# Gated cross-attention layer: the order of the first slots is changed, half by half of the tokens

## The chip, the core and the metric

The kernel runs on one core of one Trainium2 chip. Its engines are PE (TensorE, matmuls, with PEld its weight loads), DVE (VectorE), ACT (ScalarE), POOL (GpSimd) and SP (SyncE, which here issues every DMA). Each engine takes its instructions strictly in its own order; semaphores tie the engines to each other. The metric is the device time of one execution in microseconds.

## The reference, cut to what matters

800 tokens (8 sequences of 100, width 1024), a context of which the first 100 rows per sequence can be seen under the causal mask, 16 heads of 64, and a feed-forward of width 4096 with quantised weights and activations:

```
x = x + tanh(g_xattn) * xattn(layernorm(x), ctx)
x = x + tanh(g_ffn)   * bitlinear(gelu(bitlinear(layernorm(x), w1)), w2)

xattn:     scores = q @ k^T / sqrt(64), masked where key index > query index
           softmax(scores) @ v, heads joined, @ Wout^T
bitlinear: xq = round(x * 127/max|x|)/..., wq = clip(round(w / mean|w|), -1, 1) * mean|w|
```

The mean of |w1| over the whole matrix is needed before the first weight of w1 can be rounded.

## The kernel before, in words

**Layout.** Activations are kept transposed, features on the partitions. The 800 tokens are two halves of 400 (four sequences each). Wq, Wkv and Wout are cut into 8 blocks of 128 output features, "columns" c = 0 to 7, of two heads each. Q and the output projection are made from a 16-bit high part and a 16-bit low part of both factors: each of the 8 parts of a product is three matmuls of 400 columns (`split_product`, L1257). So Q of one column and one half, a unit `(c, "Q", half)`, is 24 matmuls. The high part of a weight block comes from ACT (`split_hi`, L648), the low part from DVE (`split_lo`, L898), after a scale that needs the block's largest value: DVE reduces it (`largest`, L864), PE spreads it over the partitions (a unit `(c, "M", 0)`, L1280, or L1312 within the scores), DVE makes the scale (`scale`).

**The head.** x arrives by rows. LN1 takes its sums on DVE (`ln1_stats`, L930) and ACT (`ln1_sums`); the rows are normalised by DVE (L949, even rows) and POOL (L588, odd rows), a half at a time. PE turns each of 16 pieces (8 per half, `turn_x`, L1247, four transposes each) into a bank, ACT copies the high part out (`copy_xn`, L640), DVE makes the low part (`xn_low`, L956, here "a low"). Five banks take turns.

**The slots.** The attention is a software pipeline of 32 slots, one per group of one head and one half for a column; scores are made for two groups at a time, in even slots (`scores`, L1315 for the mask and L1321 for the heads). A table, `slot_units`, says which projections go with which slot. In its slot a group's scores are made; then come the row minima on DVE (L1038; scores are negated), the exponentials on ACT (L719), the reciprocal of the sums on DVE (L1030), the normalisation on POOL (L597), the transposes on PE (`turn_p`, L1331) and the product with V (`weigh_v`, L1344). The same slots carry the first pass over w1: tile k of 32 is loaded by SP (L472) and its |w1| sum taken in slot 2k // 5, the odd tiles by DVE (L976), the even ones by ACT (L684). Four buffers hold the tiles, so a load waits for the sum of the tile four before it. The second pass, which rounds w1, starts behind slot 14 on POOL (L561).

**What sets the order.** Nothing is scheduled by a program: each engine's block is written out, and an engine that waits holds up all that is behind it. SP loads Wq 2 when the low half of Wq 0 is done (their buffer is shared) and Wq 3 when that of Wq 1 is done; both loads stand ahead of the slot loop, and all tile loads from tile 4 on stand behind them (tile 4 in slot 1; Wkv 2 and tiles 5 to 7 in slot 2):

```
            load_wq(2)
            load_wq(3)
            for s in range(LAST_SLOT + 1):
```

V has a scale of its own: DVE reduces the context and Wv (`v_magnitudes`, L908), PE spreads both (unit `MAX_V`, L1277), DVE finishes it (`attn_scale`, L873 to L923).

Of the kernel before, what the change touches and what calls it, by code (L numbers as in the profile page):

```python
# [23 lines left out]
ALU = mybir.AluOpType  # L24
# [10 lines left out]
HB = B // 2  # L35
KC = H // P
# [28 lines left out]
def flamingo_layer(nc, x_tok, x_t, ctx_t, wq, wkv, wv, wout, w1, w2, g_attn, g_ffn, out_t):  # L65
    with ExitStack() as ctx:
# [6 lines left out]
        def sems(names):  # L73
# [56 lines left out]
        mask = region_m[0:S, :].bitcast(BF16).rearrange("p (b k) -> p b k", b=HB)  # L130
# [30 lines left out]
        ctx_in, g_in = (sem(n) for n in ("ctx_in", "g_in"))  # L161
# [10 lines left out]
        x_normed_pool, tr1_done, xn_hi, xn_lo = sems("x_normed_pool tr1_done xn_hi xn_lo")  # L172
# [28 lines left out]
        job_slot = {4 * (c - 2): c for c in range(2, KC)} | {9 + 2 * o: KC + o for o in range(KC)}  # L201
        slot_units = {-2: [(0, "K", 0), (0, "K", 1), (0, "V", 0), (0, "V", 1), (1, "K", 0), (1, "K", 1),
                           (1, "V", 0), (1, "V", 1), (0, "M", 0)],
                      -1: [(0, "Q", 0), (1, "M", 0), (0, "Q", 1)]}
        for c in range(1, KC):
            s = 4 * (c - 1)
            slot_units[s] = [(c, "K", 0), (c, "K", 1)] if c > 1 else []
            slot_units[s + 1] = [(c, "Q", 0)]
            slot_units[s + 2] = [(c, "Q", 1)]
            slot_units[s + 3] = [(c, "V", 0), (c, "V", 1)] if c > 1 else []  # L210
# [3 lines left out]
        slot_units[3] = [MAX_V] + slot_units[3]  # L214
# [5 lines left out]
        for c in range(1, KC):  # L220
# [29 lines left out]
        ORDER = [0, 1] + [job for s in sorted(peaks_at) for job in peaks_at[s]]  # L250
# [4 lines left out]
        SUMMED = [0, 2, 4]  # L255
        OWN = [slice(1, HB, 2), slice(HB + 1, B)]
        NSUMMED = [2, 3]

# [184 lines left out]
        def _(sp):  # L443
# [45 lines left out]
            load_wq(1)  # L489
            sp.dma_start(gates[:, 0:1], g_attn).then_inc(g_in, 16)  # L490
# [42 lines left out]
        def _(pool):  # L533
            pool.memset(ident[:], 0.0).then_inc(pool_own, 1)
            pool.memset(ident_b[:], 0.0).then_inc(pool_own, 1)
            pool.memset(mask, 0.0).then_inc(pool_own, 1)
# [3 lines left out]
            pool.wait_ge(pool_own, 5)  # L540
            for m in (ident, ident_b):
# [3 lines left out]
            pool.affine_select(out=mask, in_=mask, compare_op=ALU.is_ge, fill=BIG, base=0,  # L545
                               pattern=[[0, HB], [-1, S]], channel_multiplier=1).then_inc(consts_made, 1)
# [37 lines left out]
            def ln1_norm(half):  # L584

                pool.wait_ge(ln1_ready, half + 1)
                for b in range(half * HB + 1, (half + 1) * HB, 2):
                    nc.gpsimd.tensor_scalar(x_rows[:, b, :], x_rows[:, b, :], tiny[:, 2, b:b + 1], tiny[:, 6, b:b + 1],  # L588
                                            ALU.mult, ALU.add).then_inc(x_normed_pool, 1)
# [24 lines left out]
        def _(act):  # L614
# [20 lines left out]

            def copy_xn(m):
# [3 lines left out]
                nc.scalar.copy(xn_T[:, 0, c, half * HALF:(half + 1) * HALF], bank[3 + m % 5][:, 0:HALF])\  # L640
# [56 lines left out]
            ln1_sums(4)  # L697
# [12 lines left out]
            nc.scalar.activation(gt[:], gates[:], ACT.Tanh).then_inc(gate_done, 1)  # L710
            for s in range(NGROUP + 3):
# [126 lines left out]
        def _(dve):  # L838
# [21 lines left out]
            def largest(job):  # L860
# [6 lines left out]
                    .then_inc(peaks_made if job < 2 else diag_made, 1)  # L867
# [13 lines left out]
            def scale(job):  # L881
                g = wg[:, job:job + 1]
                if job < 2:
# [68 lines left out]
            def xn_low(m):  # L952
# [3 lines left out]
                nc.vector.tensor_tensor(xn_T[:, 1, c, t], bank[3 + m % 5][:, 0:HALF], xn_T[:, 0, c, t], ALU.subtract)\  # L956
# [40 lines left out]

            ctx_magnitude()
# [17 lines left out]
            split_lo(1)  # L1016
# [16 lines left out]
            for s in range(NGROUP):  # L1033
                for job in peaks_at.get(s, []):
                    peak(job, s)
                for g in (s, s + 1) if s % 2 == 0 else ():
# [528 lines left out]
```

## Time and profile before

| | |
|---|---|
| median of 3 runs | 463.17 us (462.88 to 463.76) |
| the profiled execution | 462.29 us, its span 460.4 us |
| busy | PE 431.1 us (94%), DVE 276.5 (60%), ACT 267.2 (58%), POOL 151.8 (33%) |
| mean granted TensorE clock | 0.981 of full |
| chain that ended last, by engine | PE 57%, DVE 15%, POOL 9%, ACT 7%, issue 6%, DMA 4% |

The shares are averages over stages with different limits. Three stages matter here. The head, to 50 us, in which PE has long idle stretches and part of which runs at half the clock; the first slots, from 50 to 75; and the slots behind them, to 222, after which the output projection and the feed-forward follow. In the views, a line number is that of the kernel; "out<-in" names the tiles; the bracket at the end of a timeline row gives the idle time ahead of it and what ended it.

### The profile page before, as it was taken

To read this page: it belongs to the slowest core of one execution; us is meant where nothing else is said; L and a number is where in the kernel's file an instruction comes from. 1 tells how busy PE (TensorE), PEld (TensorE's weight loads), DVE (VectorE), ACT (ScalarE), POOL (GpSimd) and SP (SyncE) were. 2 spreads that over 40 slices of the span, in tenths; PEclk is the share of its full clock that TensorE was granted. 3 is DMA by queue.
4 is the path that set the end of the run, shared out by engine and by line. 5 is a ranking of instruction groups with operands and counts; after the bars stand their busy time and mean duration, and the time that the engine had idled before them with its cause. 6 is when DMAs were issued, how large, how long until landed. Compare 5 with 4: busy or idle time off the path is not lost.

```text
span 460.4 us, 8059 instructions
## 1 busy us (share of the span) xinstructions
PE 431.1 (94%) x2948; PEld 265.6 (58%) x2948; DVE 276.5 (60%) x577; ACT 267.2 (58%) x596; POOL 151.8 (33%) x145
## 2 busy tenths in 40 slices
PE   5849989999999998898999999999979999999996
PEld 2636656776866675665566654544534466655553
DVE  1796786869797877732226626798876764112222
ACT  1844779786878999964578945578755640000000
POOL 1220012111476889510001021777657760000000
PEclk9976999999999999999999999999998999999999
DMA  8971398996288887897398441588897972010101
GB/s 231 245 292 46 136 329 291 345 357 237 66 327 301 300 296 264 275 353 258 112 362 275 165 138 47 181 212 266 177 237 208 248 118 76 35 53 37 38 37 38
DMA packets 51807, 92.18 MB, mean 200 GB/s; under 512 B 29720, under 2 KB 31768, under 8 KB 51640
## 3 DMA queue, kind: packets, MB, share of 16 engines
q1 hardware_dynamic: 51768, 91.67, 62.8%
q8 instruction: 24, 0.39, 0.3%
q14 instruction: 15, 0.12, 0.1%
HBM read 81.82 MB, written 3.28 MB: 185 GB/s over the span
## 4 chain that ended last, share of the span: by engine, by line
PE 57%; DVE 15%; POOL 9%; ACT 7%; issue 6%; DMA 4%; SPq 1%; ACTq 0%; POOLq 0%; DVEq 0%
PE pair L1257 21%; PE pair L1466 19%; PE pair L1429 7%; POOL region_i L561 6%; DMA region_w<-x_tok 3%; DVE region_w L970 2%; DVE h_part L1136 2%; POOL region_i L581 2%; PE bank L1344 2%; ACT region_aw L790 2%; PE pair L1289 2%; DMA stage<-w 2%; POOL region_q L597 1%; ACT region_w L672 1%; ACT region_q L719 1%
## 5 line engine op out<-in xcount | busy, mean ns | idle before, releaser
L561 POOL TENSOR_SCALAR region_i<-stage,wtot 128x1024 int16<-128x1024 f32 x64 | 78.9, 1243 | 49.0 <-DVE region_w L970 25.9
L1429 PE MATMUL pair<-region_w,region_q 128*128 128x512 fp8e4 (+1 forms) x448 | 89.5, 383 | 1.2 <-ACT region_aw L790 1.1
L1257 PE MATMUL pair<-region_x,region_w 128*128 128x400 f16 x384 | 71.0, 338 | 1.5 <-DVE region_w L898 1.5
L1257 PE MATMUL pair<-region_aw 128*128 128x400 f16 x384 | 66.8, 333 | 1.5 <-ACT region_h L659 1.5
L1429 PEld LDWEIGHTS pair<-region_w,region_q 128*128 128x128 bf16 (+1 forms) x448 | 39.4, 99 | 47.9 <-issue 2.5
L597 POOL TENSOR_TENSOR region_q<-region_q,srcp 100x400 f32<-100x400 f32 x32 | 29.8, 931 | 98.4 <-DVE srcp L1030 98.4
L1257 PEld LDWEIGHTS pair<-region_x,region_w 128*128 128x128 f16 x384 | 36.7, 99 | 29.7 <-issue 3.9
L1257 PEld LDWEIGHTS pair<-region_aw 128*128 128x128 f16 x384 | 37.2, 98 | 27.9 <-issue 1.7
L684 ACT ACTIVATE region_i<-stage 128x1024 bf16<-128x1024 f32 x45 | 47.9, 1065 | 5.4 <-DMA stage<-w 3.8
L1225 DVE TENSOR_TENSOR region_q<-pair,region_q 128x384 f32<-128x384 f32 (+1 forms) x16 | 9.2, 574 | 61.0 <-PE pair L1466 58.2
L1466 PE MATMUL pair<-region_aw,region_w 128*128 128x416 bf16 x256 | 45.2, 339 | 0.0
L1466 PE MATMUL pair<-region_h,region_w 128*128 128x384 bf16 x256 | 42.8, 326 | 0.0
L1136 DVE TENSOR_REDUCE h_part<-region_aw 128x1 f32<-128x1024 f32 x25 | 30.4, 1215 | 17.5 <-ACT region_aw L790 17.5
L672 ACT ACTIVATE region_w<-region_i 128x1024 fp8e4<-128x1024 int16 x37 | 38.8, 1080 | 1.6 <-POOL region_i L561 1.6
L1466 PEld LDWEIGHTS pair<-region_aw,region_w 128*128 128x128 fp8e4 x256 | 25.1, 98 | 19.9
L790 ACT ACTIVATE region_aw<-pair,row 128x1024 f32<-128x1024 f32 x25 | 27.8, 1112 | 14.5 <-PE pair L1429 14.5
L581 POOL TENSOR_SCALAR region_i<-region_aw,row 128x1024 int16<-128x1024 f32 x25 | 30.9, 1246 | 11.0 <-DVE row L1145 5.5
L719 ACT ACTIVATE region_q<-bank,least 100x100 f32<-100x100 f32 x84 | 28.3, 373 | 10.4 <-DVE least L1038 10.4
L1466 PEld LDWEIGHTS pair<-region_h,region_w 128*128 128x128 fp8e4 x256 | 24.9, 98 | 16.2 <-issue 0.4
L1283 PE MATMUL pair<-region_c,region_w 128*128 128x400 f32 x64 | 26.5, 557 | 7.4 <-DMA region_w<-wkv 5.7
L1289 PE MATMUL pair<-region_w,region_c 128*100 128x128 f32 x256 | 29.8, 275 | 0.5 <-ACT region_h L665 0.5
L1289 PEld LDWEIGHTS pair<-region_w,region_c 128*100 128x100 f32 x256 | 28.4, 167 | 2.3 <-ACT region_h L665 1.1
(166 smaller groups left out, 632.3 us busy)
## 6 DMA issues: line engine op xcount, KB each, us to landing
stage<-w SPq DMA_DIRECT2D x120, 512.0 KB, 4.7
region_w<-wq SPq DMA_DIRECT2D x8, 512.0 KB, 4.8
region_w<-wout SPq DMA_DIRECT2D x8, 512.0 KB, 4.5
region_x<-x_t SPq DMA_DIRECT2D x4, 800.0 KB, 7.3
region_w<-x_tok SPq DMA_DIRECT2D x8, 384.0 KB, 13.0
region_w<-wkv SPq DMA_DIRECT2D x8, 256.0 KB, 4.8
out_t<-region_q SPq DMA_DIRECT2D x8, 208.0 KB, 1.9
out_t<-region_q SPq DMA_DIRECT2D x8, 192.0 KB, 1.9
```

Of the source, the lines that this page charges most:

```text
L561: nc.gpsimd.tensor_scalar(wint[:, int_slot(t), :], stage_tile(n), wtot[:, p // 2, 2:3], 0.0, ALU.mult, ALU.add).then_inc(w_int, 1)
L581: nc.gpsimd.tensor_scalar(hint[:, c % 2], h_rows[:, t % 2, c, :], row[:, 8, t:t + 1], 0.0, ALU.mult, ALU.add).then_inc(h_int, 1)
L597: nc.gpsimd.tensor_tensor(sm[:, g % NSM], sm[:, g % NSM], srcp[:, g % 2, :].to_broadcast([S, HB, S]), ALU.mult).then_inc(normed, 1)
L672: nc.scalar.activation(quantised_tile(t), wint[:, int_slot(t), :].rearrange("p (k m) -> p k m", k=KC), ACT.Sign, saturate=False).then_inc( ...
L684: nc.scalar.activation(wint[:, 0, :].bitcast(BF16), stage_tile(n), ACT.Abs, accum_out=wsum[:, p // 2, i:i + 1]).then_inc(abs_done, 1)
L719: last = nc.scalar.activation(sm[:, s % NSM, b, :], score_bank(s)[0:S, b * S:(b + 1) * S], ACT.Exp, bias=least[:, s % 4, b:b + 1], scale=-1.0,
L790: nc.scalar.activation(h_rows[:, t % 2, c, :], pair[i % 2][:, :], ACT.Gelu, scale=row[:, 6, t:t + 1])\
L1136: last = nc.vector.tensor_reduce(h_part[:, t % 2, c:c + 1], h_rows[:, t % 2, c, :], AX.X, ALU.max, apply_absolute_value=True)
L1257: last = nc.tensor.matmul(out, wk[a], xk[b], start=(k == first and n == 0), stop=(k == final and n == 2))
L1289: last = nc.tensor.matmul(out[0:S, b * P:(b + 1) * P], ctx_sb[:, k, n * S:(n + 1) * S], w[:, LC + k, :], start=(k == 0), stop=(k == LC - 1))
L1429: last = nc.tensor.matmul(out[g * REST:g * REST + w, :], x, w1_q[:, j:j + 4, kk, :], start=(kk == 0), stop=(kk == KC - 1))
L1466: last = nc.tensor.matmul(bank[(2 + u) % 4][:, 0:(CUT, WIDE)[half]], w2_q[:, o, kk, :], hq[half][:, kk, :], start=(kk == 0), stop=(kk == F ...
```

## The change

Half 0 is taken through its lows, its Q and its first scores before half 1's LN1 is finished. Half 1's eight pieces are turned after the first scores, over three banks (5, 6, 7, since banks 3 and 4 then hold scores); Q of half 1 and M 1 go to slot 1, Q of column 1 to slots 2 and 3, M 2 to slot 2, MAX_V and the end of V's scale from slot 3 to slot 4, V's magnitudes on DVE from slot 2 to slot 3. In LN1 DVE keeps its rows, POOL keeps one row of each half and ACT takes one. The mask becomes a product over 50 rows: for each half of the keys a matrix of steps (50 rows, one query per column) times a diagonal of large numbers, and a second copy on partitions 64 to 113, brought there by a DMA, serves the second head.

```diff
@@ slots
-        job_slot = {4 * (c - 2): c for c in range(2, KC)} | {9 + 2 * o: KC + o for o in range(KC)}
+        NFIRST = 3
+        job_slot = {4 * (c - 2): c for c in range(NFIRST, KC)} | {9 + 2 * o: KC + o for o in range(KC)}
 ...
-                      -1: [(0, "Q", 0), (1, "M", 0), (0, "Q", 1)]}
+                      -1: [(0, "Q", 0)], 1: [(0, "Q", 1), (1, "M", 0)], 2: [(1, "Q", 0), (2, "M", 0)],
+                      3: [(1, "Q", 1)]}
...
-        slot_units[3] = [MAX_V] + slot_units[3]
+        slot_units[4] = [MAX_V] + slot_units[4]
...
-        for c in range(1, KC):
+        for c in range(3, KC):
             s = 4 * (c - 1)
             part_of_q[s, (c, "Q", 0)] = range(2)
...
+        NORM_POOL, NORM_ACT = (1, 5), (3, 7)
+        def x_bank(m):
+            return bank[3 + m % 5 if m < KC else 5 + (m - KC) % 3]
@@ SP
             load_wq(1)
+            sp.wait_ge(consts_made, 6)
+            sp.dma_start(mask[HD:HD + SH, :], mask[0:SH, :]).then_inc(mask_in, 16)
@@ ACT
+            def ln1_norm(half):
+                act.wait_ge(ln1_ready, half + 1)
+                b = NORM_ACT[half]
+                nc.scalar.activation(x_rows[:, b, :], x_rows[:, b, :], ACT.Identity, bias=tiny[:, 6, b:b + 1],
+                                     scale=tiny[:, 2, b:b + 1]).then_inc(x_normed_act, 1)
...
             for m in range(3):
                 copy_xn(m)
+            split_hi(0)
+            for m in range(3, 5):
+                copy_xn(m)
+            ln1_sums(4)
+            for m in range(5, KC):
+                copy_xn(m)
             ln1_root(1)
-            split_hi(0)
-            for m in range(3, 2 * KC):
+            ln1_norm(1)
+            copy_unit(0, "Q", 0)
+            for m in range(KC, 2 * KC):
                 copy_xn(m)
-            copy_unit(0, "Q", 0)
-            split_hi(1)
-            copy_unit(0, "Q", 1)
...
+                if s == 1:
+                    split_hi(1)
+                if s == 3:
+                    split_hi(2)
@@ DVE
+            scale(0)
+            for m in range(3):
+                xn_low(m)
             ln1_stats(6)
-            scale(0)
+            for m in range(3, 5):
+                xn_low(m)
+            split_lo(0)
             ln1_stats(7)
             ln1_norm(1)
-            for m in range(4):
+            for m in range(5, KC):
                 xn_low(m)
-            split_lo(0)
-            for m in range(4, 2 * KC):
+            for g in range(2):
+                minima(g)
+            for m in range(KC, 2 * KC):
                 xn_low(m)
             largest(1)
-            scale(1)
-            split_lo(1)
...
+                if s == 1:
+                    scale(1)
+                    largest(2)
+                    split_lo(1)
...
                 if s == 3:
+                    scale(2)
+                if s == 4:
                     attn_scale()
+                    split_lo(2)
...
-                if s == 2:
+                if s == 3:
                     v_magnitudes()
@@ PE
-                for h in range(2):
-                    nc.tensor.matmul(score_bank(2 * q + h)[0:S, 0:HALF], ident_b[0:S, 0:S],
-                                     mask.rearrange("p b k -> p (b k)"), start=True, stop=False)
+                for r in range(2):
+                    for h in range(2):
+                        masked = score_bank(2 * q + h)[0:S, 0:HALF].rearrange("p (b k) -> p b k", b=HB)
+                        rows = slice(HD * h, HD * h + SH)
+                        nc.tensor.matmul(masked[:, :, r * SH:(r + 1) * SH], mask_rows[rows, r, :], mask_keys[rows],
+                                         start=(r == 0), stop=False)
...
-            for m in range(KC + 4):
+            for m in range(2, KC):
                 turn_x(m)
-            for n in range(4):
-                project(0, "Q", 0, range(n, n + 1))
-                turn_x(KC + 4 + n)
-            project(0, "Q", 0, range(4, KC))
-            project(0, "Q", 1, range(4))
-            project(1, "M", 0)
-            project(0, "Q", 1, range(4, KC))
+            for part in (range(5), range(5, KC)):
+                project(0, "Q", 0, part)
             for s in range(NGROUP + 3):
                 if s < NGROUP and s % 2 == 0:
                     scores(s // 2)
+                if s == 0:
+                    for m in range(KC, 2 * KC):
+                        turn_x(m)
```

On PE, at the end of the head, stood before (L1247 are the transposes of x, L1257 the matmuls of Q, L1280 a spread of a peak, L1315 the mask):

```order
L1257 MATMUL pair<-region_x,region_w 128x400 x3
L1247 MATMUL bank<-ident,region_w 128x100 x4
L1257 MATMUL pair<-region_x,region_w 128x400 x3
L1247 MATMUL pair<-ident,region_w 128x100 x4
L1257 MATMUL pair<-region_x,region_w 128x400 x24
L1280 MATMUL pair<-region_d 128x128
L1257 MATMUL pair<-region_x,region_w 128x400 x12
L1315 MATMUL pair<-region_m,ident_b 100x400
```

All transposes were behind PE when the mask of the first scores came, and so were Q of both halves (48 matmuls) and M 1. In the change stands (L1297 transposes, L1307 Q, L1371 mask, L1377 the first scores, L1330 M 1):

```order
L1307 MATMUL pair<-region_x,region_w 128x400 x24
L1371 MATMUL pair<-region_m 100x4x50
L1371 MATMUL bank<-region_m 100x4x50
...
L1377 MATMUL bank<-region_h 100x100
L1297 MATMUL bank<-ident,region_w 128x100 x32
L1307 MATMUL pair<-region_x,region_w 128x400 x24
L1330 MATMUL pair<-region_d 128x128
L1371 MATMUL bank<-region_m 100x4x50
```

The scores came ahead of 32 transposes, 24 matmuls of Q and M 1.

On DVE, from the minima of slot 2 on, stood before (L976 are |w1| sums, here those of tiles 5 and 7; L886 to L893 the scale of Wq 2, L908 and L911 V's magnitudes, L873 the start of V's scale):

```order
L1038 TENSOR_REDUCE least<-pair 100x4
L1030 RECIPROCAL srcp<-ssum 100x4
L886 TENSOR_SCALAR wg<-wg 128x1
L891 TENSOR_SCALAR wi<-wg 128x1
L893 RECIPROCAL ws<-wg 128x1
L908 TENSOR_REDUCE wm<-region_aw 128x1
L911 TENSOR_SCALAR region_d<-ident,wm 128x128 x2
L976 TENSOR_REDUCE wsum<-stage 128x1 x2
L1030 RECIPROCAL srcp<-ssum 100x4
L873 TENSOR_REDUCE wg<-pair 128x2
```

In the change (L1008 the sums, L905 to L925 the scale of Wq 2, L940 and L943 V's magnitudes, L1033 minima):

```order
L1033 TENSOR_REDUCE least<-pair 100x4
L1073 RECIPROCAL srcp<-ssum 100x4
L1008 TENSOR_REDUCE wsum<-stage 128x1 x2
L1073 RECIPROCAL srcp<-ssum 100x4
L905 TENSOR_REDUCE wg<-pair 128x1
L923 TENSOR_SCALAR wi<-wg 128x1
L925 RECIPROCAL ws<-wg 128x1
L940 TENSOR_REDUCE wm<-region_aw 128x1
L943 TENSOR_SCALAR region_d<-ident,wm 128x128 x2
L1008 TENSOR_REDUCE wsum<-stage 128x1
L1033 TENSOR_REDUCE least<-bank 100x4 x2
```

The sums of tiles 5 and 7 stood behind the scale of Wq 2 and V's magnitudes and now stand ahead of them; the sum of tile 9 and the minima of slot 4, which stood behind V's scale, now stand ahead of it.

## Rows read from the trace of the kernel before

**Rows 1.** Busy time by stretch: stretch, length, busy of each engine (count), clock, DMA.

```profile
75.00:148.00 73.00, 73.00 (x634) 52.79 (x633) 59.59 (x131) 57.88 (x181) 27.40 (x26) 1.00 0.77 274
28.00:31.00 3.00, 0.00 (x0) 0.00 (x0) 2.52 (x12) 2.02 (x4) 1.06 (x1) 0.50 1.04 423
41.50:42.00 0.50, 0.50 (x7) 0.43 (x6) 0.21 (x1) 0.02 (x1) 0.00 (x0) 1.00 0.04 16
170.00:195.00 25.00, 21.89 (x194) 14.88 (x192) 19.42 (x31) 23.73 (x67) 20.13 (x17) 1.00 0.83 270
```

**Rows 2.** Chain of waits, 67 to 88 us: start, length, what.

```profile
67.38 1.18 PE pair L1257 x6
...
69.74 3.66 PE pair L1257 x21
...
75.04 3.66 PE pair L1257 x21
...
79.05 0.84 PE bank L1344 x16
...
85.11 2.88 PE pair L1283 x8
```

**Rows 3.** Timeline of DVE, 57 to 69 us: start, length, instruction, idle before.

```profile
57.82 2.27 DVE L908 TENSOR_REDUCE wm<-region_aw 128x1 f32<-128x2048 f32 x1
...
60.52 1.21 DVE L976 TENSOR_REDUCE wsum<-stage 128x1 f32<-128x1024 f32 x1
62.96 1.22 DVE L976 TENSOR_REDUCE wsum<-stage 128x1 f32<-128x1024 f32 x1 [1.23 <-DMA stage<-w]
...
64.19 0.40 DVE L873 TENSOR_REDUCE wg<-pair 128x2 f32<-128x256 f32 x1
...
65.96 1.28 DVE L898 SCALAR_TENSOR_TENSOR region_w<-region_w,ws 128x1024 f16<-128x1024 f32 x1
...
68.28 1.05 DVE L1038 TENSOR_REDUCE least<-bank 100x4 f32<-100x400 f32 x2
```

**Rows 4.** Timeline of DVE in the head, 22 to 42 us.

```profile
22.77 1.27 DVE L930 BATCH_NORM_STATS2 bn<-region_w 100x6 f32<-100x512 f32 x2
...
24.32 1.29 DVE L930 BATCH_NORM_STATS2 bn<-region_w 100x6 f32<-100x512 f32 x2
...
27.90 0.17 DVE L938 TENSOR_SCALAR tiny<-mv 100x3 f32<-100x3 f32 x1
...
29.75 1.53 DVE L949 TENSOR_SCALAR region_w<-region_w,tiny 100x1024 f32<-100x1024 f32 x2
...
31.20 0.57 DVE L956 TENSOR_TENSOR region_x<-pair,region_x 128x400 f16<-128x400 f32 x1
...
33.12 1.32 DVE L898 SCALAR_TENSOR_TENSOR region_w<-region_w,ws 128x1024 f16<-128x1024 f32 x1
...
41.13 0.57 DVE L956 TENSOR_TENSOR region_x<-bank,region_x 128x400 f16<-128x400 f32 x1 [1.09 <-ACT region_x L640]
```

**Rows 5.** Timeline of ACT and DVE around the low half of Wq 1.

```profile
47.53 1.15 ACT L648 ACTIVATE region_w<-region_w,ws 128x1024 f16<-128x1024 f32 x1 [2.08 <-DVE ws L893]
...
48.72 1.28 DVE L898 SCALAR_TENSOR_TENSOR region_w<-region_w,ws 128x1024 f16<-128x1024 f32 x1 [1.22 <-ACT region_w L648]
...
49.59 1.28 ACT L710 ACT_TABLE_LOAD   x1
...
54.58 0.33 ACT L719 ACTIVATE region_q<-bank,least 100x100 f32<-100x100 f32 x1
...
55.86 0.60 ACT L659 ACTIVATE region_h<-pair,wi 128x400 f32<-128x400 f32 x1
```

**Rows 6.** Chain of waits in the scores of slot 6, from the first mask matmul.

```profile
73.80 0.19 PE pair L1315
...
74.42 0.01 PE bank L1321
```

**Rows 7.** Timeline of SP: the issue of tile 4.

```profile
53.46 0.33 SPq L472 DMA_DIRECT2D stage<-w  x1
```

More of the change, by code:

```diff
@@ L219, in flamingo_layer @@
         part_of_q = {}
-        for c in range(1, KC):
+        for c in range(3, KC):
             s = 4 * (c - 1)
@@ L246, in projected @@
             e.wait_ge(proj_done, NUMBER[unit] + 1)
-        ORDER = [0, 1] + [job for s in sorted(peaks_at) for job in peaks_at[s]]
+        ORDER = list(range(NFIRST)) + [job for s in sorted(peaks_at) for job in peaks_at[s]]
         AT = {job: n for n, job in enumerate(ORDER)}
@@ L543, in _ @@
                                    pattern=[[-1, P]], channel_multiplier=1).then_inc(consts_made, 1)
-            pool.affine_select(out=mask, in_=mask, compare_op=ALU.is_ge, fill=BIG, base=0,
-                               pattern=[[0, HB], [-1, S]], channel_multiplier=1).then_inc(consts_made, 1)
+            for r in range(2):
+                rows = mask_rows[0:HD, r]
+                pool.affine_select(out=rows, in_=rows, compare_op=ALU.is_ge, fill=0.0, base=r * SH - 1,
+                                   pattern=[[-1, S]], channel_multiplier=1).then_inc(consts_made, 1)
+            keys = mask_keys[0:HD].rearrange("p (b k) -> p b k", b=HB)
+            pool.affine_select(out=keys, in_=keys, compare_op=ALU.not_equal, fill=BIG, base=0,
+                               pattern=[[0, HB], [-1, SH]], channel_multiplier=1).then_inc(consts_made, 1)
             def round_tile(n):
@@ L586, in ln1_norm @@
                 pool.wait_ge(ln1_ready, half + 1)
-                for b in range(half * HB + 1, (half + 1) * HB, 2):
-                    nc.gpsimd.tensor_scalar(x_rows[:, b, :], x_rows[:, b, :], tiny[:, 2, b:b + 1], tiny[:, 6, b:b + 1],
-                                            ALU.mult, ALU.add).then_inc(x_normed_pool, 1)
+                b = NORM_POOL[half]
+                nc.gpsimd.tensor_scalar(x_rows[:, b, :], x_rows[:, b, :], tiny[:, 2, b:b + 1], tiny[:, 6, b:b + 1],
+                                        ALU.mult, ALU.add).then_inc(x_normed_pool, 1)
             ln1_norm(0)
@@ L639, in copy_xn @@
                 act.wait_ge(tr1_done, m + 1)
-                nc.scalar.copy(xn_T[:, 0, c, half * HALF:(half + 1) * HALF], bank[3 + m % 5][:, 0:HALF])\
+                nc.scalar.copy(xn_T[:, 0, c, half * HALF:(half + 1) * HALF], x_bank(m)[:, 0:HALF])\
                     .then_inc(xn_hi, 1)
@@ L996, in finish_scale, with minima @@
                     .then_inc(scale_done, 1)
+            def minima(g):
+                dve.wait_ge(scores_done, g + 1)
+                nc.vector.tensor_reduce(least[:, g % 4, :],
+                                        score_bank(g)[0:S, 0:HALF].rearrange("p (b k) -> p b k", b=HB),
+                                        AX.X, ALU.min).then_inc(min_done, 1)
             ctx_magnitude()
@@ L1035, in _ @@
                     peak(job, s)
-                for g in (s, s + 1) if s % 2 == 0 else ():
-                    dve.wait_ge(scores_done, g + 1)
-                    nc.vector.tensor_reduce(least[:, g % 4, :],
-                                            score_bank(g)[0:S, 0:HALF].rearrange("p (b k) -> p b k", b=HB),
-                                            AX.X, ALU.min).then_inc(min_done, 1)
+                for g in (s, s + 1) if s and s % 2 == 0 else ():
+                    minima(g)
                 if s:
                     invert_sums(s - 1)
+                if s == 1:
+                    scale(1)
+                    largest(2)
+                    split_lo(1)
                 for t in tiles_rounded(s - 1):
@@ L1242, in turn_x @@
                     pe.wait_ge(x_normed, HB // 2 * (half + 1))
-                    pe.wait_ge(x_normed_pool, HB // 2 * (half + 1))
-                if m >= 5:
+                    pe.wait_ge(x_normed_pool, half + 1)
+                    pe.wait_ge(x_normed_act, half + 1)
+                if 5 <= m < KC:
                     pe.wait_ge(xn_lo, m - 4)
+                if m >= KC:
+                    pe.wait_ge(xn_lo, max(KC, m - 2))
                 for b in range(HB):
-                    last = nc.tensor.transpose(bank[3 + m % 5][:, b * S:(b + 1) * S],
+                    last = nc.tensor.transpose(x_bank(m)[:, b * S:(b + 1) * S],
                                                x_rows[:, half * HB + b, c * P:(c + 1) * P], ident[0:S, 0:S])
```

38 lines of the change are left out of this document (25 added, 13 removed).

## The prediction

> **What bounds the kernel now.** I read first the busy shares of stretches, then the chain of waits, then the timeline of each engine around the slots that the change touches. In the stretches the reader is to see that PE is busy for 73.00 of the 73.00 us from 75 to 148, at the full clock: there every microsecond by which PE starts later is paid at the end, and every one it is spared is won [rows 1]. So I price the change by one anchor: the moment at which PE weighs V for groups 2 and 3 (in slot 6), 79.05 us in the chain [rows 2]. Ahead of it PE is not dense. What held it there is seen on DVE: the |w1| sum of tile 7 waits until 62.96 us for its DMA, and behind it in the queue stand the scale of V (64.19) and the low half of Wq 2 (65.96), for which Q of column 2 waits until 67.38 [rows 2, 3]. So two things decide: when SP's tile loads start, and what stands on DVE between tile 7's sum and Q of column 2.
>
> **The change part by part.** The sum is made in the times of the profiled execution (462.29 us around its span of 460.4; the median of the runs, 463.17, is 0.9 above it); the difference is then put on the median.
>
> The head on DVE. Up to 22.77 us, where the statistics of row 5 begin, DVE does what it did. Then follow: one row of statistics (1.55, 22.77 to 24.32), two more with the scale of Wq 0 (3.58, 24.32 to 27.90, so the scale is 0.48), five lows (0.48 each: four take 31.20 to 33.12), the low half of Wq 0 (1.3), the small steps of LN1 (1.85, to 29.75), two norms (1.45, to 31.20), lows 5 to 7 (1.53) [rows 4]. 22.77 + 1.55 + 3.58 + 2.4 + 1.3 + 1.85 + 1.45 + 1.53 = 36.4 us. Q of half 0 does its first five parts ahead of that; the last three (nine matmuls at 0.174, from 3.66 for 21 [rows 2]) end at 38.0. The copy (0.60 and some 0.15 of handing over [rows 5]) and the first scores (1.24: from the first mask, 73.80, to 75.04 [rows 2, 6]) end at 40.0. Dealing LN1's rows to three engines only lets the transposes of half 0 start sooner; DVE sets these times anyway.
>
> Half 1. Its transposes now stand behind those scores and turn over three banks. The first low comes 1.1 us after the scores (the wait of 1.09 for transpose and cast ahead of one low), and eight lows at 0.57 end at 45.7 [rows 4]. Q of half 1 takes 24 matmuls, 4.2 us, and ends at 49.9. Before, not only this Q but also the low half of Wq 1 was done by 50.0 (48.72 + 1.28 [rows 5]): the time won at the first scores is spent again, on transposes that nothing covers.
>
> The low half of Wq 1. It needs M 1, which now stands behind that Q on PE, and ACT's high half. ACT's last cast ends near 45.1; table load, tanh, four exponentials and two abs tiles take 4.99 (49.59 to 54.58), four exponentials more 1.28 (to 55.86), the copy of Q 0.60, the high half 1.15, and DVE's low half 1.28 [rows 5]: 54.4 us, against 50.0. That is the earliest; were Q of half 1 at half the clock throughout, it would be 4.2 later, 58.6. I take 54.5, since all these rows are at the full clock.
>
> What is queued behind it. SP loads Wq 3 only after that low half, and all tile loads from tile 4 on stand behind this load in SP's queue. Before, Wq 3 went at 50 and tile 4 at 53.46, when ACT had freed a buffer; now the buffers are free early and the queue stands at Wq 3. From tile 4's issue to tile 7's sum it took 62.96 - 53.46 = 9.5 us [rows 3, 7]. Now tile 4 is issued at 54.9, and Wq 3 (0.52 MB, 1.24 us at the 423 GB/s of the fastest stretch [rows 1]) goes along; with its 0.4 us of head start that adds 0.8. Tile 7 lands at 65.2. Bounds: all 2.88 MB (Wq 3, four tiles and half as much of Wkv) at 423 GB/s, 54.9 + 6.8 = 61.7; and the old 9.5 stretched by the bytes (2.88 against 2.36 MB) behind the late low half, 59.0 + 11.6 = 70.6.
>
> What stands behind tile 7's sum. Before: the scale of V and the low half of Wq 2. Now also the scale of Wq 2 and the magnitudes of V (slot 3 in place of 2), tile 9's sum and two minima, because the low half went to slot 4. From the landing: sum and reciprocal 1.23, scale 0.48, magnitudes of V 2.70 (57.82 to 60.52), tile 9's sum 1.21, minima 1.05, scale of V 1.77 (64.19 to 65.96), low half 1.28, handing over 0.14 [rows 3, 4]: 9.9 us in place of 4.4. Q of column 2 starts at 75.1. PE, which comes to MAX_V at about 65 (two Q, two turns and a score block after 54.6), waits there until the magnitudes are made, 69.6: 4.6 us. K of column 2, a turn and a weighing then fit into the rest of the gap. So from Q of column 2 to the anchor it needs 79.05 - 67.38, less turn and weighing (1.18, 68.56 to 69.74) and 0.18 of masks, 10.3 us [rows 2]. The anchor comes at 85.4, 6.3 us later.
>
> Masks. Two matmuls of 400 columns (0.19 us for the first, 0.36 together) become four of 200 on two halves of the rows. The scores on these two halves start 0.01 apart [rows 6], so I take them two at a time: 0.18 won for two groups. One after another they would win nothing; if weight loads set the pace they might lose 0.1. Twelve such pairs come behind the anchor, five of them before 148 where PE is dense, the others where other engines may cover it. All of them are worth 2.2, half of them 1.1; I take 1.6. The mask's DMA and its selects lie long ahead of their first use.
>
> Sum: +6.3 - 1.6 = +4.7, 467.0 by the profiled execution, **467.9** on the median.
>
> **The rivals.**
>
> Faster: the tiles are there when DVE asks. The place is tile 7's sum. PE would then run from Q of column 1 (54.6) without a wait: two Q 8.4, two turns 0.7, a score block 1.1, MAX_V and K 3.2 (K: 2.88 [rows 2]), turn and weighing 1.2; Q of column 2 at 69.2, the anchor at 79.5, +0.4, and with all masks won, -2.2, 461.4. It begins to win where tile 7 lands before 60.5 (79.05 + 1.6 - 10.3 - 9.9). For it: tiles 0 to 2 are summed early, so several loads can go at once. Against it: 2.88 MB from 54.9 to 60.5 is over 510 GB/s, where rows 1 reach 423. The Trainium skill ("DMA: Bandwidth & Descriptors", section "Where 436 GB/s comes from") has the HBM side bind a load at about 358 GB/s; by that estimate tile 7 lands no earlier than 62.9. The trace has been above that figure for three microseconds, so its 423 stands as the bound here.
>
> Slower still: the clock. From 28 to 31 PE did nothing and the granted clock was 0.50 (1.2 GHz); it was back at 1.00 (2.4 GHz) only at 41.5, ten microseconds after the lows that PE had waited for (31.20) [rows 1, 4]. If it falls in the new wait, MAX_V, K, turn and weighing (4.4) take up to 4.4 more, of which 1.1 lie in the wait for the low half: +3.3, 471.2. For it: the wait of 4.6 is longer than the idle stretch shown. Against it: PE is dense up to that wait, and the rows show one fall, not how soon one comes. The Trainium skill ("TensorE: Matmul & The Clock Gate", section "HAM oscillation — how this bites in real kernels") describes this, a wait that lowers the clock so that the next piece starts slow. By that rule this rival would be the likeliest, at 471.2; one fall in the trace agrees, and I leave it second.
>
> No change: the 4.7 us are given back behind 148, where PE does wait (21.89 busy of 25.00 from 170 to 195 [rows 1]). For it: rounding on POOL and ACT sets the pace there, not PE. Against it: that stage begins when all |w1| sums are in, and these come later by the same shift. 463.2.
>
> **How the numbers follow.** My forecast 0.55, the clock 0.25 (471.2), faster 0.12 (461.4), no change 0.08. The likeliest case alone runs from 463.8 (tile 7 at 61.7, all masks won) to 471.9 (low half of Wq 1 at 58.6, the loads as taken). The range goes from the no-change case to over the clock's, 463.0 to 472.0, and leaves out the faster case and the worst of the late ones. About 0.2%, 0.9 us, is what the runs can tell from no change: faster 0.12, within it 0.09, slower 0.79.
>
> **What would show it.** In the profile after: first scores ending near 40, half 1's eight transposes behind them; Wq 1's low half ending at 54 to 55, the load of Wq 3 right behind it and tile 4 right behind that; DVE waiting for tile 7 until about 65; PE waiting four to five us for the magnitudes of V; the anchor near 85, and the same shift at 148; masks in pairs, 0.18 us for two groups. I am wrong if tile 7 is there when its sum comes, if PE has no wait of over 2 us at MAX_V, or if the shift of the anchor is gone at 148.

## The result, and the profile after

The changed kernel takes 467.37 us (median of 7 runs, 465.18 to 474.0); the kernel before, run beside it on the same chip, 462.33 (461.83 to 463.76). The ratio is 1.0096 (95% interval 1.0068 to 1.0123): slower by 4.4 us, 3.1 to 5.7. The ratios here and below leave disturbed runs out and so need not be the quotient of the medians. The profiled execution took 467.37 us around a span of 465.6; before it was 462.29 around 460.4.

Busy time by stretch of the changed kernel (stretch, length, busy of each engine with its count of instructions, granted clock, DMA share, GB/s), which answers to [rows 1]:

```profile
28.00:31.00 3.00, 0.84 (x3) 0.44 (x4) 3.00 (x5) 2.54 (x6) 0.00 (x0) 0.67 1.03 418
45.70:51.50 5.80, 5.77 (x25) 2.93 (x25) 2.79 (x6) 5.57 (x22) 0.85 (x1) 0.71 0.01 3
55.30:61.10 5.80, 5.71 (x24) 2.92 (x25) 2.12 (x4) 0.98 (x2) 0.85 (x1) 0.71 0.83 283
66.80:69.50 2.70, 0.31 (x8) 0.14 (x4) 2.67 (x4) 2.54 (x4) 0.42 (x1) 1.00 0.89 325
69.60:74.40 4.80, 4.80 (x10) 2.63 (x11) 4.63 (x12) 1.91 (x9) 0.85 (x1) 0.64 0.45 136
75.00:148.00 73.00, 72.93 (x660) 52.54 (x661) 58.59 (x133) 56.85 (x181) 24.28 (x23) 1.00 0.74 266
```

PE is again dense from 75 to 148. Behind the head's own stretch at 0.67 (28 to 31) stand three stretches at a clock of 0.64 to 0.71, and one, 66.8 to 69.5, in which PE does next to nothing. SP's timeline answers to [rows 7]:

```profile
30.08 25.52 SPq L457 DMA_DIRECT2D region_w<-wq  x2
55.65 0.43 SPq L482 DMA_DIRECT2D stage<-w  x1
```

The first row is the loads of Wq 2 and Wq 3 together: the second of them ends the row at 55.60, and tile 4 goes out right behind it, 2.2 us later than before. DVE's timeline answers to [rows 3, 5]:

```profile
53.97 1.28 DVE L930 SCALAR_TENSOR_TENSOR region_w<-region_w,ws 128x1024 f16<-128x1024 f32 x1
...
62.43 1.22 DVE L1008 TENSOR_REDUCE wsum<-stage 128x1 f32<-128x1024 f32 x1 [5.00 <-DMA stage<-w]
64.99 1.22 DVE L1008 TENSOR_REDUCE wsum<-stage 128x1 f32<-128x1024 f32 x1 [1.34 <-DMA stage<-w]
...
66.65 2.27 DVE L940 TENSOR_REDUCE wm<-region_aw 128x1 f32<-128x2048 f32 x1
68.95 0.48 DVE L943 TENSOR_SCALAR region_d<-ident,wm 128x128 f32<-128x128 f32 x2
...
73.29 1.28 DVE L930 SCALAR_TENSOR_TENSOR region_w<-region_w,ws 128x1024 f16<-128x1024 f32 x1
```

The low half of Wq 1 (53.97) is done at 55.25. DVE then waits 5.00 and 1.34 us for tiles 5 and 7, and only behind tile 7 come the magnitudes of V (66.65, 68.95) and the low half of Wq 2 (73.29). PE's timeline shows who waits for them:

```profile
36.51 1.68 PE L1307 MATMUL pair<-region_x,region_w 128*128 128x400 f16 x9 [1.20 <-DVE region_x L988]
38.88 0.28 PE L1371 MATMUL pair<-region_m 50*100 50x200 bf16 x1 [0.68 <-ACT region_h L683]
38.88 0.28 PE L1371 MATMUL bank<-region_m 50*100 50x200 bf16 x1
...
39.89 1.25 PE L1297 MATMUL bank<-ident,region_w 100*128 100x100 f32 x12
...
45.73 5.90 PE L1307 MATMUL pair<-region_x,region_w 128*128 128x400 f16 x24 [1.28 <-DVE region_x L988]
...
55.39 5.90 PE L1307 MATMUL pair<-region_x,region_w 128*128 128x400 f16 x24 [2.00 <-DVE region_w L930]
...
61.53 4.23 PE L1307 MATMUL pair<-region_x,region_w 128*128 128x400 f16 x24
...
69.58 0.80 PE L1327 MATMUL pair<-region_d,ones 128*128 128x256 f32 x2 [2.46 <-DVE region_d L943]
70.17 4.46 PE L1333 MATMUL pair<-region_c,region_w 128*128 128x400 f32 x8
...
75.74 4.23 PE L1307 MATMUL pair<-region_x,region_w 128*128 128x400 f16 x24
```

The same 24 matmuls take 5.90 us at 45.73 and 55.39, and 4.23 at 61.53 and 75.74, so the first two units ran partly at the lower level of the clock (1.2 GHz in place of 2.4); K takes 4.46 behind the wait at MAX_V, 2.88 before [rows 2]. The chain of waits carries the shift on; the first row is the anchor (start, length, what):

```profile
85.90 0.84 PE bank L1400 x16
96.01 0.84 PE bank L1400 x16
105.92 0.84 PE bank L1400 x16
116.32 0.84 PE bank L1400 x16
126.45 0.86 PE bank L1400 x16
210.31 0.86 PE bank L1400 x16
...
274.27 4.08 PE pair L1307 x24
```

and the same weighings in the chain of the kernel before, behind the anchor at 79.05 [rows 2]:

```profile
89.36 0.84 PE bank L1344 x16
...
99.50 0.84 PE bank L1344 x16
109.90 0.84 PE bank L1344 x16
120.26 0.86 PE bank L1344 x16
203.85 0.86 PE bank L1344 x16
...
267.81 4.08 PE pair L1257 x24
```

Row by row the changed kernel is later by 6.85, 6.65, 6.42, 6.42, 6.19, then 6.46 and 6.46 us. The spans differ by 5.2: the last 1.25 us very likely come from a piece of the kernel before that was slow in that one profile, 345 to 350 us at a clock of 0.66, where the changed kernel shows 1.00 from 345 to 365:

```profile
345.00:350.00 5.00, 4.51 (x14) 1.78 (x15) 3.73 (x3) 3.70 (x5) 5.00 (x5) 0.66 0.44 150
```

### The profile page after: what moved, and what is told of

Read it like the earlier page. It is cut to its first block, busy times and chain, and to the rows that moved or that the text cites. A ratio compares the mean times of both kernels' runs of the same rounds, so it can differ in the third digit from the quotient of the medians.

```text
span 465.6 us, 8123 instructions
## 1 busy us (share of the span) xinstructions
PE 431.5 (93%) x2979; PEld 264.3 (57%) x2979; DVE 278.4 (60%) x576; ACT 269.4 (58%) x598; POOL 150.6 (32%) x146
## 4 chain that ended last, share of the span: by engine, by line
PE 54%; DVE 14%; POOL 9%; issue 7%; ACT 7%; DMA 7%; SPq 1%; ACTq 0%; POOLq 0%; DVEq 0%
PE pair L1307 20%; PE pair L1522 19%; POOL region_i L579 6%; DMA stage<-w 4%; PE pair L1485 4%; PE pair L1333 3%; DVE h_part L1183 2%; DVE region_w L1002 2%; PE bank L1400 2%; ACT region_aw L822 2%; POOL region_i L599 2%; PE pair L1339 2%; POOL region_q L615 1%; DMA region_aw<-region_c 1%; DVE region_x L988 1%
## 5 line engine op out<-in xcount | busy, mean ns | idle before, releaser
L1485 PE MATMUL pair<-region_w,region_q 128*128 128x512 fp8e4 (+1 forms) x448 | 88.1, 379 | 1.7 <-ACT region_aw L822 1.7
L1307 PE MATMUL pair<-region_x,region_w 128*128 128x400 f16 x384 | 74.7, 352 | 7.7 <-DVE region_w L930 5.2
L1307 PE MATMUL pair<-region_aw 128*128 128x400 f16 x384 | 66.8, 333 | 1.5 <-ACT region_h L683 1.5
L1307 PEld LDWEIGHTS pair<-region_x,region_w 128*128 128x128 f16 x384 | 37.9, 102 | 40.3 <-issue 16.4
L1307 PEld LDWEIGHTS pair<-region_aw 128*128 128x128 f16 x384 | 37.2, 98 | 27.9 <-issue 1.7
L1333 PE MATMUL pair<-region_c,region_w 128*128 128x400 f32 x64 | 28.3, 587 | 8.4 <-DMA region_w<-wkv 5.9
L1002 DVE TENSOR_SCALAR region_w<-region_i 128x1024 fp8e4<-128x1024 int16 x27 | 27.2, 1008 | 6.6 <-POOL region_i L579 6.5
```

What stands on the lines that cost most here:

```text
L1002: nc.vector.tensor_scalar(quantised_tile(t), wint[:, int_slot(t), :].rearrange("p (k m) -> p k m", k=KC), 1.0, -1.0, ALU.min, ALU.max, sat ...
L1307: last = nc.tensor.matmul(out, wk[a], xk[b], start=(k == first and n == 0), stop=(k == final and n == 2))
L1333: last = nc.tensor.matmul(out[:, 0:HALF], w[:, k, :], ctx_sb[:, k, t], start=(k == 0), stop=(k == LC - 1))
L1485: last = nc.tensor.matmul(out[g * REST:g * REST + w, :], x, w1_q[:, j:j + 4, kk, :], start=(kk == 0), stop=(kk == KC - 1))
```

## The experiments

Two places are followed in each profile: the start of Q of column 2, and the weighings that stand at 120.26 and 203.85 in the kernel before, with the interval between them (83.59 there, 83.86 in the changed kernel). Each experiment has a short name, e1 to e10. One profile is one execution, and the heads of these profiles differ in the clock, so times of a profile are compared with that in mind.

**Tiles ahead of Wq 3 (e1).** The wait for tiles 4 to 7 should come from SP's queue.

```
-            load_wq(3)          # ahead of the tile loads of slot 2
+                if s == 2:      # behind them
+                    load_wq(3)
```

> The changed kernel, but SP loads Wq 3 behind the tiles of slot 2 (4 to 7) and not ahead of them. My theory (SP's queue stands at Wq 3 until the low half of Wq 1 is done, so tile 7 comes late and PE waits for V's magnitudes): tile 4 is issued near 49 us in place of 55.65, tile 7's sum starts near 61 in place of 65.0, PE's wait of 2.5 us at MAX_V is gone, Q of column 2 starts near 71.6 in place of 75.8, and the time falls by about 4 us against the changed kernel (about 467), to 463, a ratio to the kernel before of 1.001. Rival 1 (half-clock stretches on PE alone make it late): Q of column 2 is not earlier than 74.5 and the time stays within 1 us of the changed kernel. Rival 2 (DMA bandwidth, not the queue): tile 7 lands where it did, 65, and nothing is won.

464.40 us, ratio 1.0052 (1.0022 to 1.0083): about 2 us of the 4.4 come back (the two intervals, 1.0022 to 1.0083 and 1.0068 to 1.0123, overlap a little). Tile 4 goes out at 47.95. On PE the change is as the theory had it:

```profile
44.83 4.22 PE L1308 MATMUL pair<-region_x,region_w 128*128 128x400 f16 x24 [1.28 <-DVE region_x L989]
...
53.46 4.22 PE L1308 MATMUL pair<-region_x,region_w 128*128 128x400 f16 x24 [1.37 <-DVE region_w L931]
...
63.43 0.70 PE L1328 MATMUL pair<-region_d,ones 128*128 128x256 f32 x2
63.97 2.85 PE L1334 MATMUL pair<-region_c,region_w 128*128 128x400 f32 x8
68.08 2.19 PE L1308 MATMUL pair<-region_x,region_w 128*128 128x400 f16 x12
```

No wait at MAX_V, K at full speed, Q of column 2 at 68.08 in place of 75.74. Some 3.6 us of these 7.7 are not the edit's: in this profile Q of half 1 started 0.9 earlier and ran at full clock, 4.22 behind the same wait of 1.28 us that was followed by 5.90 in the changed kernel. In e5 below, which has the same order of loads and a slow head like the changed kernel's, Q of column 2 starts at 71.66. At 119.19 the kernel is 1.07 us ahead of the kernel before; at 205.22 it is 1.37 behind it. So the queue behind Wq 3 caused the wait, and a second loss lies behind 120 us. It is taken up below.

**V ahead of the tile sums (e2).** The scale of Wq 2 and the magnitudes of V are put into DVE's slot 2, ahead of the sums of tiles 5 and 7.

```
-                if s == 3:
+                if s == 2:
                     scale(2)
+                    v_magnitudes()
...
-                if s == 3:
-                    v_magnitudes()
```

> The changed kernel, but DVE makes the scale of Wq 2 and V's magnitudes in slot 2, ahead of the sums of tiles 5 and 7 (SP as in the change). My theory (what counts is what stands on DVE behind tile 7's sum): PE's wait at MAX_V is gone, tile 7's sum starts near 66 to 67, Q of column 2 starts near 72.5 in place of 75.8, and the time falls by 3 us against the changed kernel, to about 464, ratio 1.003. Rival (the order on DVE does not count, since DVE catches up): within 1 us of the changed kernel, ratio 1.008 to 1.010.

467.13 us of 6 runs, ratio 1.011 (1.0058 to 1.0162): no gain that can be told, though the profiled run's span was 462.9. MAX_V no longer waits, but the wait goes to the next user of DVE's queue:

```profile
45.60 4.22 PE L1306 MATMUL pair<-region_x,region_w 128*128 128x400 f16 x24 [1.28 <-DVE region_x L988]
...
64.20 0.70 PE L1326 MATMUL pair<-region_d,ones 128*128 128x256 f32 x2
64.74 2.85 PE L1332 MATMUL pair<-region_c,region_w 128*128 128x400 f32 x8
...
71.83 5.90 PE L1306 MATMUL pair<-region_x,region_w 128*128 128x400 f16 x24 [3.06 <-DVE region_w L930]
```

PE waits 3.06 us for the low half of Wq 2, and then runs Q at the low clock, 5.90. The size that I expected (-3) failed: moving one reader of DVE's queue ahead leaves the other behind the tiles. The first row is Q of half 1: up to there this kernel is the changed kernel, the wait of 1.28 is the same, and yet it ran at full clock. So the low clock at that place belongs to the execution, not to the order of the instructions alone; e1 and e2 show 4.22 there, the changed kernel, e5, e7 and e8 5.67 to 5.90.

**M 1 in the middle of Q of half 1** (e3), with the two halves of Wq 1 put ahead of what stood before them.

```
+                    project(0, "Q", 1, range(4))
+                    project(1, "M", 0)
+                    project(0, "Q", 1, range(4, KC))
...
```

> The changed kernel, but M 1 stands in the middle of Q of half 1 on PE, ACT makes the high half of Wq 1 ahead of the exponentials of slot 1, and DVE its low half ahead of the peak of Wq 2. My theory (the low half of Wq 1 is what lets SP go on): it ends near 53 in place of 55.25, tile 7's sum starts near 63 in place of 65, and the time falls by 2 us against the changed kernel, to about 465, ratio 1.005. Rival (it is the transposes and half 1's lows, 36 to 46 us, that lose the time, whatever comes behind): within 0.7 us of the changed kernel.

465.55 us, ratio 1.0069 (1.0036 to 1.0101), as expected; the intervals overlap that of the changed kernel, so the gain of 1 to 2 us is likely, not certain. The low half of Wq 1 ends at 51.87, tile 4 goes out at 52.28, tile 7's sum starts at 61.29, Q of column 2 at 71.02. The interval behind is 85.77 (122.56 to 208.33), 1.9 us more than in the changed kernel. The chain shows where most of it goes:

```profile
198.08 4.89 PE pair L1307 x18
```

In the changed kernel this piece, at 201.74, takes 3.21. In this profile the clock is 0.82 to 0.84 from 195 to 205, behind 1.5 us in which PE does nothing; e2's profile has as long a gap from 195 to 200 and stays at 1.00, its piece taking 3.20. So 1.7 us of the 1.9 are a slow piece of this one execution and need not be the edit's.

**The mask alone** (e4), on the kernel before: of the change's diff only what touches the mask.

```
-                    nc.tensor.matmul(score_bank(2 * q + h)[0:S, 0:HALF], ident_b[0:S, 0:S], ...)
+                        nc.tensor.matmul(masked[:, :, r * SH:(r + 1) * SH], mask_rows[rows, r, :], mask_keys[rows], ...)
```

> The kernel before with only the mask of 50 rows. My theory (two masks at a time, 0.165 us won for each pair of groups where PE is dense): the scores of the slots from 75 to 148 us come earlier step by step, 0.8 us by 148; with what stands behind, 0.8 to 1.6 us won, ratio 0.997 to 0.998. Rival 1 (masks one after another, or the switch of the array's mode costs): 0, ratio 1.000. Rival 2 (all that is won on PE is lost again in the stage from 148 to 195 where other engines set the pace): 0.8 us at 148 and under 0.3 at the end.

462.74 us, ratio 1.001 (0.9975 to 1.0045). PE is ahead by 1.54 us at 108.36 and by 1.76 at 118.50, and by 0.18 at 203.67: the rival holds at the end, the theory up to 120 us. Not all of the lead is the mask's: at 46.18, ahead of the first mask, PE was already 0.57 early (46.75 before), since the clock had risen sooner (0.58 from 36 to 41, 0.50 in the kernel before), which leaves the masks 1.2 us at most by 118.50. And e9 below, which has the old mask, is 0.72 ahead at 119.54.

**Where it is lost.** In e1 one instruction on the chain behind 120 us stands out: DVE's clip of tile 9 (the step of the rounding that follows POOL's). Most clips take 0.66 us. This one took 1.33 in the kernel before (DVE; idle before it in brackets); the clip at 182.43 is long too, but it is so in all runs but e8 (3.52 or 3.53) and makes no difference between them:

```profile
141.13 0.66 DVE L970 TENSOR_SCALAR region_w<-region_i 128x1024 fp8e4<-128x1024 int16 x1
144.73 1.33 DVE L970 TENSOR_SCALAR region_w<-region_i 128x1024 fp8e4<-128x1024 int16 x1 [2.17 <-POOL region_i L561]
```

The same clip in e1, in the mask's run (e4), and then what POOL did in e1 at that time:

```profile
143.66 3.53 DVE L1003 TENSOR_SCALAR region_w<-region_i 128x1024 fp8e4<-128x1024 int16 x1 [2.18 <-POOL region_i L580]
```

```profile
142.94 2.43 DVE L981 TENSOR_SCALAR region_w<-region_i 128x1024 fp8e4<-128x1024 int16 x1 [2.17 <-POOL region_i L572]
```

```profile
143.59 0.85 POOL L616 TENSOR_TENSOR region_q<-region_q,srcp 100x400 f32<-100x400 f32 x1
144.43 2.21 POOL L580 TENSOR_SCALAR region_i<-stage,wtot 128x1024 int16<-128x1024 f32 x2
```

In e1 the clip starts within POOL's row of 0.85 us and ends at 147.19, 0.55 after both tiles of POOL are through (146.64). In the mask's run it took 2.43: one tile less. The Trainium skill ("SBUF — State Buffer", section "SBUF: two separate sides") says that the port pair which DVE and GpSimd share is an exclusive lock, held for a whole instruction, between GpSimd and a DVE instruction in a 2-port mode or with two inputs from SBUF. These rows agree with a lock; whether the clip is of such a kind they don't show. In e1 the chain runs through the clip and through DVE's queue behind it; the clock fell too, to 0.50 from 150 to 152, but there the chain is on DVE and not on PE. In e4 it does not: there it runs through a tile of POOL (148.04, 2.95 us, where one takes 1.1) and a tile's load (153.81, 5.58), so that the clip took e4's gain is argued, not seen. I gave that one clip to ACT, in e1 (e5), with the mask alone (e6), and by itself (e9).

```
-            return t % (3 if t < NTILE else 2) == 0
+            return t % (3 if t < NTILE else 2) == 0 and t != 9
```

> The changed kernel with tiles loaded ahead of Wq 3 (as in e1_tiles_first), and one clip of the rounding, that of tile 9, given from VectorE to ScalarE. In e1's trace PE stands 1.1 us ahead of the kernel before at the weighing near 119 us (119.19 against 120.26) and 1.4 us behind it at the one near 205 (205.22 against 203.85): 2.4 us are lost between. There VectorE's clip of tile 9, alone 0.66 us elsewhere, took 3.53 us beside two GpSimd instructions; in the kernel before it took 1.33. Theory (the clip starves beside GpSimd and what follows it on VectorE is late): with the clip gone from VectorE the interval from the weighing near 119 to the one near 205 falls from 86.0 to about 84 us, and the time from 464.4 to about 462.4 us. Rival (the stream of weight tiles through GpSimd's rounding sets the pace there, whichever engine clips): interval 85 to 86, time 464.4 us as before.

463.51 us, ratio 1.001 (0.9984 to 1.0037); interval 83.65 (122.15 to 205.80) in place of 86.03. The theory's interval holds. The shorter interval could have come from the later start alone, by 2.96 us; but counted from POOL's first rounding (122.42 in e1, 125.38 here) the next clip on DVE comes 31.1 us on in e1 and 27.9 here, and the one behind it 40.9 and 38.5, so what stood behind the clip of tile 9 did move up. Up to the clip of tile 9 this is e1's program, in an execution whose head is as slow as the changed kernel's (both units of Q start 0.12 us later, at 45.85 and 55.51, and take 5.90). Against the changed kernel it is 4.1 us ahead at Q of column 2 (71.66) and 4.3 at 122.15: that is what the order of the loads is worth on PE in these two profiles, whose heads are alike. The ratio falls by 0.4% against e1, the intervals just overlap; the absolute time is 1.1 above what I gave, in a profile whose head ran partly at the low clock again.

> The kernel before with the mask of 50 rows alone (as in e4_mask_alone), and the clip of tile 9 given from VectorE to ScalarE. e4 stood 1.76 us ahead of the kernel before at the weighing near 119 us (118.50 against 120.26) and only 0.18 ahead at the one near 204; the clip of tile 9 took 2.43 us in it. Theory (contention of that clip with GpSimd eats the gain): the interval between those weighings falls from 85.2 towards 83.6 us, and the time from 462.7 to about 461.2 us. Rival (the stream of weight tiles sets the pace): interval stays at 85, the time at 462.7 us.

Ratio 0.9964 (0.9936 to 0.9992): by the ratio 1.7 us faster than the kernel before. But the median of all 12 runs, 462.64, is that of the kernel before beside it, 462.73. The interval is 83.58, as forecast; its start, though, is only 0.29 ahead of the kernel before, 1.47 later than e4's, so that this profile does not show the mask's lead being kept. Its chain:

```profile
119.97 0.86 PE bank L1361 x16
203.55 0.86 PE bank L1361 x16
```

> The kernel before, with the clip of tile 9 given from VectorE to ScalarE and nothing else: the control for e6_mask_clip9 (ratio 0.9964). Theory (the mask saves 1.7 us on PE by 119 us, and the clip only keeps what was saved): here the clip had cost 1.33 us in place of 0.66, so at most 0.7 us can be won, the interval from the weighing near 120 to the one near 204 stays at 83.6 us or falls to 83, and the time is 462.0 to 462.7 us. Rival (the clip alone makes e6's gain and the mask nothing): about 461.0 us, interval near 82 us.

461.86 us, ratio 0.9993 (0.9959 to 1.0028): no gain from the clip by itself that can be told. Its interval was 84.40, where I had 83 to 83.6; the next clip of DVE, at 151.35, took 2.43 in it. The order of the three ratios (mask 1.001, clip 0.9993, both 0.9964) is that of the theory, but their intervals overlap. That the mask wins once the clip is out of its way is likely and not shown; e6 beats the changed kernel clearly, the kernel before at best by a little.

**The wait filled (e7).** 13 matmuls stand ahead of MAX_V in the changed kernel, to see whether K is slow because of the wait.

```
+                        for n in range(13):
+                            nc.tensor.matmul(out[:, 0:HALF], xn_T[:, 0, n % KC, 0:P], xn_T[:, 0, n % KC, 0:HALF], ...)
```

> The changed kernel with 13 matmuls of 400 columns put into PE's wait ahead of the maxima of V (67.1 to 69.6 us); they write the bank that the next matmul starts anew, so nothing else is changed. Theory (the granted clock falls because PE does nothing in that wait: K of column 2 took 4.46 us there, 2.88 before): K takes 2.9 us, Q of column 2 starts where the low half of Wq 2 ends, at 74.6 in place of 75.74, the weighing of groups 2 and 3 comes at 84.7 in place of 85.90, and the time is 466.2 us. Rival one (the clock is low there for another reason): K stays near 4.4 us, 467.4 us. Rival two (the 1.2 us are won on PE and lost behind 148 us): weighing at 84.7, time 467.4 us.

469.62 us of 4 runs, ratio 1.0128 (1.0084 to 1.0172): not faster. On PE the theory holds:

```profile
67.11 2.37 PE L1327 MATMUL pair<-region_x 128*128 128x400 f16 x13
70.11 0.70 PE L1331 MATMUL pair<-region_d,ones 128*128 128x256 f32 x2 [0.63 <-DVE region_d L943]
70.64 2.85 PE L1337 MATMUL pair<-region_c,region_w 128*128 128x400 f32 x8
```

K takes 2.85 in place of 4.46. But Q of column 2, at 75.34, now waits 0.66 for the low half of Wq 2, which came 0.6 later in this run, and the interval behind is 84.93. The clock in that wait cost PE about 1 us; at the end nothing of it can be measured. Rival two is the nearer one.

**LN1 as it was** (e8), the rest of the change kept: two rows of each half on POOL, none on ACT.

```
-                b = NORM_POOL[half]
+                for b in range(half * HB + 1, (half + 1) * HB, 2):
...
-            ln1_norm(0)             # on ACT; ln1_norm(1) likewise
```

> The changed kernel with LN1's rows as they were: two rows of each half on GpSimd (3.42 us for the two in the kernel before) and none on ScalarE (1.24 us each). What the prediction says (the dealing only lets the transposes of half 0 start sooner, VectorE sets the times anyway): transposes of half 0 begin near 23.4 us in place of 22.25, the first scores end within 0.3 us of 39.9, and the time stays at 467.4 us. Rival (the head hangs on those transposes): everything behind is 1.2 us later, 468.6 us.

467.75 us, ratio 1.0103 (1.0066 to 1.014). The transposes behind the first scores begin at 40.17 in place of 39.89, and the time is the same. The dealing of LN1 is worth nothing that can be measured. The clip of tile 9 took 3.53 us in this profile too, on the chain, and the interval is 85.08.

**All three together** (e10): e1, e3 and the clip.

> The changed kernel with three edits together: tiles loaded ahead of Wq 3 (e1_tiles_first, ratio 1.0052), M 1 in the middle of Q of half 1 with the halves of Wq 1 right behind it (e3_m1_mid_q, 1.0069), and the clip of tile 9 on ScalarE (e5_tiles_first_clip9, 1.001). Theory (tile loads and the low half of Wq 1 are two waits one behind the other, so their removal adds up): Q of column 1 no longer waits for the low half of Wq 1, Q of column 2 starts near 66 us, the weighing of groups 2 and 3 comes near 76 us against 79.05 before, and the time is about 461.5 us, 1 us below the kernel before. Rival (with the tiles early, Q of column 1 stands behind the copies and not behind the low half): as e5, about 463 us.

462.62 us, ratio 0.9997 (0.9966 to 1.0027). The rival holds: Q of column 1 starts at 53.31 (53.46 in e1), so the low half of Wq 1 is no longer what it stands behind, and Q of column 2 at 68.80, with a wait of 0.94 for DVE. The changed kernel's whole loss is gone, but the kernel before is not beaten.

## Why the prediction held, and where it was off

The sum was +4.7 us and the runs say +4.4 (3.1 to 5.7). Point by point:

- The head: first scores to end at 40.0, measured 39.9; lows of half 1 at 45.7, measured 45.6. Right. That LN1's dealing buys nothing is shown by e8.
- Q of half 1 to end at 49.9: 51.6. The step took it at full clock, "since all these rows are at the full clock"; it ran at 0.71 (5.90 us, not 4.2) in this profile, at full clock in those of e1 and e2. The low half of Wq 1 ended at 55.25, not 54.5, and tile 4 went out at 55.65, not 54.9.
- SP's queue behind Wq 3: shown by e1 and e5, where the wait at MAX_V goes, in e5 with a head as slow as the changed kernel's. Tile 7's sum came at 64.99, against 65.2: the loads took 9.3 us from tile 4's issue, 1 less than taken, which made up for the late issue. That the two cancel is luck.
- The wait at MAX_V: the maxima were made at 69.43 as predicted (69.6), but PE waited 2.46 us, not 4.6. The mis-sized term is when PE comes there: 67.1, not 65, since Q of column 1 behind its own wait of 2.00 us ran at 0.71 too.
- The clock: I had it as a rival, at +3.3. It came, and behind three waits rather than one. In the wait at MAX_V it cost K 1.6 us, of which 1.2 reached Q of column 2 (75.74, where the low half of Wq 2 ended at 74.57). The Trainium skill ("TensorE: Matmul & The Clock Gate", section "HAM oscillation — how this bites in real kernels") describes a wait behind which the next piece starts slow. The rows of this wait agree: with it filled, K took 2.85. But a wait does not always do it: behind the same 1.28 us Q of half 1 took 5.90 here and 4.22 in e1 and e2. The rival's 3.3 us took MAX_V, K, turn and weighing at half the clock; only K ran slow to speak of, and the slow Q of column 1 went into the wait at MAX_V, which it shortened.
- The anchor: 85.4 predicted, 85.90 measured, +6.85 in place of +6.3, by those 1.2 us less what DVE was early.
- The masks: 0.18 per pair predicted, and three of the four steps behind the anchor shrink by 0.20 to 0.23. Worth 1.6 in the sum; in the profile 0.66 up to 126 us and 0.39 at 210. This term was mis-sized, since I counted on masks behind 148 and did not ask what takes the gain back there. DVE's clip beside POOL is one candidate; e4 and e6 fit it and do not show it.
- So the anchor was 0.55 us later than I had it and the masks won 1.2 less, both on the slow side: the profile stands at +6.46 where I had +4.7. The runs' +4.4 is nearer to my sum than these terms earn: the mechanism held, that the number is so close is luck. The profiles themselves end 5.2 apart because of the slow piece of the kernel before; how often such pieces come in unprofiled runs I can't see.
- The faster rival: its condition, tiles in time, was made in e1. Q of column 2 then came at 68.08, earlier than the 69.2 I gave, but the time was 464.40 and not 461.4: the rival's price was wrong because what PE had won by 119.19 (1.07 us) was lost again by 205.22 (1.37 behind), in good part at the clip of tile 9. The rival that gives all of it back was wrong too: 6.46 of 6.85 us passed through.

Open: why e7 loses 1 us between the two weighings with a clip of 1.33 and the clock at 1.00 throughout, what takes e4's lead behind 120 us, and why the clock in the head stays up in some executions and not in others.

## What to carry to other kernels

When a step is moved, follow what it holds up in the queue of the engine that loads: here a weight load waited for a late half, and all tile loads stood behind it; putting them ahead gave back about half the loss. Price a new wait twice, once for its length and once for the slow piece behind it, and ask then which of PE and the engine it waits for is late next. A gain on a dense engine is worth only what the next stage lets through: look there for an instruction that is much longer than its own kind, see whether the chain runs through it, and see in the granted clock whether that one execution was slow there.

## What the hardware showed unexpectedly

One DVE instruction of 0.66 us took 1.33, 2.43 or 3.53 us beside POOL, steps of 1.10, the length of one of POOL's tile instructions: in e1 it did not get its turn after the first of them. Two matmuls on two halves of the rows start together to the hundredth (38.88 twice), so that four masks of 200 columns and 16 scores end one us after they began. And the runs of one kernel spread by more than the change: those of e5 from 459.37 us at a mean clock of 0.993 to 465.75 at 0.977.
